# Transposes of the QKV stage issued one and a half tiles later, from four buffers

**Profile.** How to read it: one execution, slowest core, us unless ns; L and a number is a source line. 1 busy time by engine, 2 the same in 40 slices (tenths; PEclk the granted TensorE clock), 3 DMA queues, 4 the chain that set the end, 5 groups by cost and what they waited for, 6 DMA issues and landing times. The chain is left out here.

```text
span 3144.1 us, 36562 instructions
## 1 busy us (share of the span) xinstructions
PE 2972.3 (95%) x13024; PEld 1922.0 (61%) x13024; DVE 1074.0 (34%) x1312; ACT 1619.7 (52%) x2007; POOL 199.5 (6%) x141
## 2 busy tenths in 40 slices
PE   7999986999999999999999999585999999999998
PEld 7898972444444444444444444474888888888887
DVE  6888860211212121221212121333334333333332
ACT  3333324666666666666666666233444444444442
POOL 3323204400000000000000000000000000000000
PEclk7999997999999999999999999797999999999999
DMA  5454544222222212212221210552121221221221
GB/s 210 145 187 157 167 142 139 85 65 69 62 71 63 71 48 69 64 61 72 61 71 50 70 56 25 184 198 99 51 84 46 88 84 48 88 84 47 88 67 46
DMA packets 216969, 281.45 MB, mean 90 GB/s; under 512 B 14848, under 2 KB 123904, under 8 KB 215936
## 3 DMA queue, kind: packets, MB, share of 16 engines
q1 hardware_dynamic: 210144, 263.94, 26.4%
q10 hardware_dynamic: 5248, 10.49, 0.9%
q0 software_dynamic: 1440, 5.31, 0.6%
HBM read 193.96 MB, written 85.72 MB: 89 GB/s over the span
## 5 line engine op out<-in xcount | busy, mean ns | idle before, releaser
L847 ACT ACTIVATE prob<-ps 128x1024 f32<-128x1024 f32 (+1 forms) x1088 | 979.2, 976 | 510.9 <-PE ps L900 510.9
L910 PE MATMUL ps<-prob,vp 128*64 128x512 f32 x2048 | 949.6, 601 | 2.7 <-DMA vp<-v_scratch 2.7
L911 PE MATMUL ps<-prob,vp 128*37 128x512 f32 x2048 | 942.5, 598 | 0.0
L900 PE MATMUL ps<-qT,kT 110*128 110x512 f32 x2048 | 563.3, 412 | 25.4 <-DMA qT<-m_scratch 24.1
L900 PEld LDWEIGHTS ps<-qT,kT 110*128 110x128 f32 x2048 | 361.2, 189 | 348.9 <-ACT prob L847 195.1
L911 PEld LDWEIGHTS ps<-prob,vp 128*37 128x37 f32 x2048 | 207.6, 114 | 391.4 <-issue 391.4
L864 DVE COPY osb<-ps 101x512 f32<-101x512 f32 x64 | 44.3, 692 | 948.2 <-PE ps L911 948.2
L910 PEld LDWEIGHTS ps<-prob,vp 128*64 128x64 f32 x2048 | 254.6, 136 | 118.2 <-issue 109.5
L1174 ACT ACTIVATE act<-ps,f1b_t 128x512 f32<-128x512 f32 x144 | 99.2, 689 | 428.6 <-PE ps L1314 428.5
L1314 PE MATMUL ps<-dh_hi,w_hi 128*128 128x512 f32 x720 | 282.4, 392 | 21.4 <-DVE dh_hi L70 13.5
L870 DVE RECIPROCAL rlb<-rlb 101x256 f32<-101x256 f32 x128 | 215.3, 1724 | 247.0 <-DMA rlb<-l_scratch 247.0
(11 more groups left out here) (140 smaller groups left out, 2906.9 us busy)
## 6 DMA issues: line engine op xcount, KB each, us to landing
w_raw<-w SPq DMA_DIRECT2D x144, 320.0 KB, 2.8
qk_hi_scratch<-aw SPq DMA_DIRECT2D x32, 576.0 KB, 3.1
qk_lo_scratch<-aw SPq DMA_DIRECT2D x32, 576.0 KB, 4.4
kT<-qk_hi_scratch SPq DMA_DIRECT2D x128, 144.0 KB
qT<-qk_hi_scratch SPq DMA_DIRECT2D x128, 144.0 KB
v_scratch<-stv SPq DMA_DIRECT2D x32, 512.0 KB, 2.6
vp<-v_scratch SPq DMA_DIRECT2D x16, 1024.0 KB, 5.4
xb<-xT SPq DMA_DIRECT2D x8, 1280.0 KB, 10.4
```

The lines of the kernel that those rows point to most:

```text
L847: act.activation(prob[:, slot, h0 * BLK:h1 * BLK], src, ACT.Exp).then_inc(exp_done, 1)
L900: mm = pe.matmul(out, kT[:, r, h, kt * P:(kt + 1) * P], qT[:, c % 2, h], start=True, stop=True)
L910: pe.matmul(O[0:64], vp[:, r, kt, 0:64], prob[:, j, 0:BLK], start=kt == 0, stop=kt == NT - 1)
L911: pe.matmul(O[64:VW], vp[:, r, kt, 64:VW], prob[:, j, BLK:2 * BLK], start=kt == 0, stop=kt == NT - 1).then_inc(pv_mm, 1)
```

**Timings so far.**

- median of 3 runs: 3144.52 us (3142.62 to 3148.13)
- the profiled execution: 3145.86 us, span 3144.1 us
- busy over the span: PE 2972.3 us, ACT 1619.7, DVE 1074.0, POOL 199.5
- 200 to 250 us: PE busy 48.86 us, DVE 41.01, ACT 18.41, granted clock 1.00
- 350 to 400 us: PE busy 44.89 us, DVE 39.66, ACT 16.17, granted clock 0.98
- 420 to 440 us (last block): PE busy 20.00 us, DVE 12.08, ACT 4.84, granted clock 1.00
- 460 to 480 us (end of the stage): PE busy 2.76 us, DVE 8.70, ACT 5.14, granted clock 0.57

**Task.**

```python
mod = silu(c) @ ada_w.T + ada_b
shift_msa, scale_msa, gate_msa, shift_mlp, scale_mlp, gate_mlp = split(mod, 6)
h = rmsnorm(x, g1, D) * (1 + scale_msa) + shift_msa
qkv = h @ qkv_w.T + qkv_b                      # to q, k, v: (B, 16, N, 36)
q = rmsnorm(q, qg, 36) * 36 ** -0.5
k = rmsnorm(k, kg, 36)
o = softmax(q @ k.T) @ v
x = x + tanh(gate_msa) * (o @ proj_w.T + proj_b)
h2 = rmsnorm(x, g2, D) * (1 + scale_mlp) + shift_mlp
x = x + tanh(gate_mlp) * (gelu(h2 @ fc1_w.T + fc1_b) @ fc2_w.T + fc2_b)
```

**Change tried.** The transposes of tile tt - 2 are issued between the two halves of tile tt, where those of tile tt - 1 stood behind both; `stq` has four buffers where it had two. ScalarE's copy of the transposed tile moves ahead of the tile's square, VectorE's subtraction ahead of the second eviction, and the store follows by one tile. Two tiles are left for the end where one was. The scratch for dynamic DMAs is halved to 8192 bytes.

```diff
-        stq = sb(st, "stq", [P, 2, 2 * D])
+        stq = sb(st, "stq", [P, TPB, 2 * D])
 # SyncE, in each tile
-                            if t > 0:
-                                store_qk(tt - 1, P * (TPB * it + r * NT + t - 1))
+                            if t > 1:
+                                store_qk(tt - 2, P * (TPB * it + r * NT + t - 2))
                             elif r == 1:
-                                store_qk(tt - 1, P * (TPB * it + TPB - 1))
+                                store_qk(tt - 2, P * (TPB * it + TPB + t - 2))
                             elif not first:
-                                store_qk(tt - 1, P * (TPB * it + NT - 1))
+                                store_qk(tt - 2, P * (TPB * it + NT + t - 2))
                 iterate(sp, NIT, body)
+                store_qk(NTILES - 2, B * N - 2 * P)
                 store_qk(NTILES - 1, B * N - P)
 # ScalarE
                 def tile(i, t):
                     tt = TPB * i + t
+                    if not (isinstance(tt, int) and tt < 2):
+                        turned(tt - 2)
                     act.wait_ge(evac_done, 2 * tt + 2)
                     wait(act, red_done, tt)
-                    act.activation(sqb, stq[:, t % 2], ACT.Square).then_inc(sqt_done, 1)
-                    if not (isinstance(tt, int) and tt == 0):
-                        turned(tt - 1)
+                    act.activation(sqb, stq[:, t], ACT.Square).then_inc(sqt_done, 1)
                     act.wait_ge(red_done, tt + 1)
                     act.activation(rt[:], ssb[:], ACT.Sqrt).then_inc(rt_done, 1)
 ...
+                turned(NTILES - 2)
                 turned(NTILES - 1)
 # VectorE
                             evac(tt, i, t, 0, early)
                             if not (first and r == 0 and t == 0):
-                                scale(tt - 1, t + 1)
+                                scale(tt - 1, (t + 3) % TPB)
                             if more and t == 1:
                                 prep_dve(dve, i + 1, 1 - r, 1)
+                            if not (first and r == 0 and t < 2):
+                                turned_low(tt - 2)
                             evac(tt, i, t, 1, early)
                             dve.wait_ge(sqt_done, tt + 1)
                             dve.tensor_reduce(ssb[:], sqb.rearrange("p (g d) -> p g d", d=HD), AX.X,
                                               ALU.add).then_inc(red_done, 1)
                             for m in DOTS[t]:
                                 dot(it, i, r, m)
-                            if not (first and r == 0 and t == 0):
-                                turned_low(tt - 1)
                 iterate(dve, NIT, body)
-                scale(NTILES - 1, 1)
+                scale(NTILES - 1, TPB - 1)
+                turned_low(NTILES - 2)
                 turned_low(NTILES - 1)
 # TensorE
                         mm.then_inc(qkv_mm, 1)
                         if t == 1 and h == 0 and not (last and r == 1):
                             sum_squares(i + 1)
-                    if not (first and r == 0 and t == 0):
-                        turn(tt - 1, t + 1)
+                        if h == 0 and not (first and r == 0 and t < 2):
+                            turn(tt - 2, (t + 2) % TPB)
                 iterate(pe, NIT, body)
-                turn(NTILES - 1, 1)
+                turn(NTILES - 2, TPB - 2)
+                turn(NTILES - 1, TPB - 1)
 # everywhere: stq[:, t % 2] becomes stq[:, t]
-    nc = bacc.Bacc("TRN2", target_bir_lowering=False, num_devices=1)
+    nc = bacc.Bacc("TRN2", target_bir_lowering=False, num_devices=1, dynamic_dma_scratch_size=8192)
```

More of the change, by code:

```diff
@@ L464, in scale @@
                     dve.wait_ge(t_scl, tt + 1)
-                    qk = stq[:, t % 2].rearrange("p (g d) -> p g d", d=HD)
+                    qk = stq[:, t].rearrange("p (g d) -> p g d", d=HD)
                     dve.tensor_tensor(qk, qk, rt[:].unsqueeze(2).to_broadcast([P, QKG, HD]),
@@ L480, in evac @@
                     both = bias[:, 2 * h * PIECE:(2 * h + 2) * PIECE].rearrange("p (n c) -> p n c", n=2)
-                    dve.tensor_tensor(stq[:, t % 2, 2 * h * PQK:(2 * h + 2) * PQK].rearrange("p (n c) -> p n c", n=2),
+                    dve.tensor_tensor(stq[:, t, 2 * h * PQK:(2 * h + 2) * PQK].rearrange("p (n c) -> p n c", n=2),
                                       ps[:, 2 * h:2 * h + 2, 0:PQK], both[:, :, 0:PQK], ALU.add)
@@ L559, in turn @@
                     for c in range(QKC):
-                        mm = pe.transpose(TP[:, c * P:(c + 1) * P], stq[:, t % 2, c * P:(c + 1) * P], ident[:])
+                        mm = pe.transpose(TP[:, c * P:(c + 1) * P], stq[:, t, c * P:(c + 1) * P], ident[:])
                     mm.then_inc(turn_mm, 1)
```

**Predicted.** It took VectorE's chain in the QKV stage as the bound, with TensorE just behind: -19.2 us of waits for products, +5.6 third-tile waits, +2.4 at the end gave -11.2 us, 3133 us, between 3122 and 3145.

**After the run.** Slower: a run takes 0.55% more time than it did.

The changed kernel takes 3163.60 us (median of 6 runs, 3162.32 to 3165.29) against 3146.77 us before (6 runs): ratio 1.0055, 95% interval 1.0042 to 1.0068. It is slower by 0.55%, where 0.4% faster was forecast. The profiled executions have spans of 3162.8 and 3144.1 us, 18.7 us apart.

A forecast was written before the change was run, and what follows sets the result against it.

The forecast's parts named there:

- strongest way to the other side: QKV stage: late-landing stores stall ScalarE, VectorE, then TensorE in a ring, 2 to 3 us a block; about 3152 us; slower 0.11.
- the spells at a lower clock: QKV stage: TensorE's lower-clock spells following its 20.5 us of operand waits were to go with those waits.
- TensorE's waits for scaled queries and keys: QKV stage, 80 to 465 us: 20.5 us in 14 waits before transposes, to vanish as operands are scaled half a tile before.
- VectorE's idle time for TensorE's products: QKV stage, 80 to 465 us: VectorE's 19.2 us of waits, the most its chain can gain, all taken off.
- The new wait in the third tile: Each block's third tile: VectorE waits 3.7 us for ScalarE's affines and copies; 0.8 us worse in seven blocks, 5.6 in all.
- The end of the stage: End of QKV: two tiles remain; the last tile's scaling precedes the second last's subtraction and store, adding 2.4 us.
- The stages behind: Stages after QKV were to be untouched by the change.

**Why the prediction was wrong.**

It forecast 3133 us (range 3122 to 3145), 11 us faster; measured were 3163.6 us, 17 us slower.

**The main cause.** The transposed tile has one pair of buffers; ScalarE may copy the next tile into it only when both stores of the last have landed. The change issues the transposes half a tile later than before (one and a half tiles behind the products of their tile instead of one), and brings ScalarE's copy ahead of the square and VectorE's subtraction ahead of the second eviction. But SyncE issues in order, and in three tiles of the stage it stands first in a wait for VectorE's modulation dot products and issues a 1440 KB load of weights. In the old order the subtraction came behind these dot products, so its store would not have gone much earlier. In the new order the data is ready 7 us before the store is issued, the next copy starts 12.2 us after the issue instead of the 5.7 of the tile before, VectorE waits 9.6 to 10 us for it, and TensorE 5.1 to 5.5 us for VectorE. With wait and load put behind the stores the changed kernel took 3133.3 us instead of 3163.6, a ratio of 0.9958 to the kernel before. With the load alone put behind them and the wait left ahead it took 3145.1 us: of the 30.3 us, the load ahead of the stores is 16.6 to 18.5 us and the wait ahead of them 11.6 to 13.2 us, by how the two are compared.

The copy's start after the issue of the stores went from 12.2 us to 7.05 us when the load ahead of them was taken away, and to 6.8 us with the wait moved as well. The Trainium skill says in "DMA: Bandwidth & Descriptors", section "Queues, rings and completion order", that on each of the engines that carry out transfers the descriptors are consumed in ring order. The trace agrees with that, by the 12.2 and 7.05 us.

**The step that failed: the list of what stands between the subtraction and the next copy.** The prediction followed VectorE's chain and let the store be issued "after the second eviction". It named late landing of stores as its strongest way to the other side, with 2 to 3 us a block and 3152 us, but put it at nothing in its sum; the ring was right, its size and its place were not. It priced every block alike, while blocks without the load got 0.1, 1.4 and 1.9 us shorter and the three with it 5.8 us longer each (53.9, 53.4, 54.0 us to 59.7, 59.2, 59.9). The timeline of the kernel before would have shown it, at the same tile:

```profile
258.07 0.38 SPq L239 DMA_DIRECT2D aw<-adan  x1
...
259.34 0.38 SPq L228 DMA_DIRECT2D qk_hi_scratch<-aw  x1
...
270.75 1.14 ACT L392 ACTIVATE aw<-ps 128x1152 fp32r<-128x1152 f32 x1 [3.63 <-DMA qk_lo_scratch<-aw]
```

Already there the copy started 11.4 us after the issue of the stores behind the load (12.2 and 12.0 us in the two other such tiles); as it was due late, ScalarE waited only 3.6 to 4.2 us for their landing, and VectorE for ScalarE 2.7 to 3.3 us in each of these three tiles (9.3 us in all). With wait and load behind the stores in the kernel before, VectorE's three waits were gone and it took 3140.9 us instead of 3146.2.

**The low clock.** The prediction let the spells at a lower clock vanish with TensorE's waits. The waits stayed as long in all and became longer singly (5.1 to 5.5 us in the three long blocks, up to 2.8 before), and the granted clock over the three long blocks was 0.97, 0.94 and 0.91 where before it was 0.99, 1.00 and 1.00 (before, the low spells lay in two blocks without the load, at 0.97). These are the stretches, times by the profile's windows after:

```profile
131.00:191.00 60.00, 54.55 (x285) 51.34 (x284) 39.71 (x56) 19.14 (x21) 14.85 (x8) 0.97 0.51 161
...
241.00:300.00 59.00, 52.46 (x274) 49.14 (x273) 38.97 (x56) 18.55 (x20) 14.82 (x8) 0.94 0.52 163
...
350.00:410.00 60.00, 53.11 (x271) 49.99 (x270) 39.46 (x55) 18.87 (x21) 14.83 (x8) 0.91 0.45 139
```

The columns are the stretch, its length, busy us (and instructions) of TensorE, its weight loads, VectorE, ScalarE and GpSimd, the granted clock, the DMA share and GB/s. VectorE is busy for only 39 to 40 of 60 us: it is not work that it lacks the time for. Behind waits of 5.1 and 5.5 us TensorE's nine transposes took 2.15 us, behind waits of 1.75 us they took 1.18: there it ran at the lower of its two clock levels, 1.2 GHz instead of 2.4. With wait and load behind the stores these waits are gone, and the granted clock is 1.00 in all six stretches from 80 to 381 us.

**Where the steps held.** TensorE's waits for scaled queries and keys did go, from 20.5 us to none. VectorE's idle time for TensorE's products fell from 19.2 to 5.9 us. The new wait in the third tile was forecast as 3.7 us and measured 3.9 to 4.0. With wait and load behind the stores the changed kernel took 3133.3 us, the figure of the forecast, and 3128.7 us with the stores ahead of the second eviction as well. The agreement of 3133.3 with 3133 is luck in good part: 5 us of it are what the same move of wait and load gives the old order, and the forecast leaves out the MLP stage's 3 to 5 us. Compared at the same place of wait and load, the moved transposes gained 7.6 us, where 11.2 were forecast.

**Terms mis-sized.** Of VectorE's idle time for products the forecast took off all 19.2 us; 13.3 went. The third tile's wait was priced at 0.8 us a block, 5.6 in all, where its own figures (3.7 - (3.02 - 1.24) - 1) give 0.9 and 6.4. The end of the stage was to cost 2.4 us more and cost 3.9 (last products to first attention matmul, 35.6 to 39.5 us), of which 3.3 us up to the last copy of a transposed tile. The stages behind were to be untouched; the MLP loop took 5.3 us more. That is neither the buffers nor the scratch (934.7 us with both in the old order, 935.3 before). All four kernels with moved transposes have it, 938.7 to 940.6 us. Its cause was not found.

**What to carry to other kernels.**

When a producer is moved earlier in its engine's order, follow its product through every queue that still has the old order: a store gains nothing while the engine that issues it stands in an older wait, or has put a long load on the queue first. Issue loads with slack, and the waits that belong to them, behind stores that a single buffer hangs on; this was worth 5 us in the old order and 30 us in the new. Price a ring (copy, subtraction, store, next copy) by its worst tile, not by the mean one.

**What the runs showed of the hardware.**

- Two stores of 576 KB, the first issued 0.9 to 1.2 us after a 1440 KB load on the same queue and right behind the 512 KB store of the values, let the next copy start 12.2 to 12.9 us after issue in the changed kernel and 11.4 to 12.2 us in the kernel before, against 5.7 us in a tile with no load ahead and 6.8 to 7.05 us with the load behind.
- The issue of the second of these stores occupied SyncE's queue for 3.75 us in one of these tiles and for 0.91 us in another, and the copy came 12.2 and 12.5 us after the issue: the long issue itself is not what delays it.
- A stage can change without its code being touched: the MLP loop took 934.7 to 935.3 us in three kernels with the transposes in their old place and 938.7 to 940.6 us in four with them moved. In the changed kernel the waits of TensorE for the split weights there grew from 7.9 to 10.4 us, which is half of the 5.3; why stays open.
